# Last expert group as eight 512-row and nine 256-row blocks; convolution taps over 30 blocks; eight token buffers

## What was changed

- The last group of 14 full blocks becomes a group 7 of 8 full blocks and a group 8 of 9 blocks of 256 rows, with its own table, made after that of group 7 from what each list still holds. There are 70 blocks in all.
- Every block function takes its number of tiles (4 or 2) from `tiles(J)`. The small blocks alternate between two pairs of the four output banks. A small block still loads the whole w1 of its expert.
- The taps: nine units of 64 channels by 2 bands of 8 rows, in place of three of that form and six of 32 channels by 4 bands; they start three beats ahead of the experts and then take 4, 1 or 0 slots of a beat, depending on what else VectorE has there.
- `xn` has 8 buffers and not 6, `x1` has 2 and not 3; `zrow` lies in `n_out`; the pads are filled by a copy within DRAM.

```diff
-        QUOTA = [2 * BATCH * (g + 1) - (E - 1) for g in range(NG - 1)] + [2 * NB + E - 1]
+        QUOTA = [2 * BATCH * (g + 1) - (E - 1) for g in range(NG)]
+        QUOTA.append(QUOTA[-1] + 2 * (E - 1) + E - 1)
+        def tiles(J):
+            return ROWS if J < B0[NG] else ROWS // 2
...
         def unit_d(d):
-            if d < 3:
-                return 64 * d, 64, 0, 2
-            return 32 * (d - 3), 32, 2, 4
+            return 64 * (d % 3), 64, d // 3 * 2, 2
         def units_before(s):
-            return 3 if s < NQ + BATCH else UD
+            return 3 * ((s - NQ) // BATCH + 1)
-        slots_d = [(n, k) for n in range(n_a, n_beats) for k in (2, 4, 5)][:UD * len(TAPS_D)]
+        slots_d = []
+        for n in range(n_a - 3, n_beats):
+            if n < n_a:
+                ks = (1, 3, 5)
+            elif at(gate_at, n) is not None:
+                ks = ()
+            elif at(gate_at, n - 1) is not None or at(proj_at, n - 1) is not None:
+                ks = (5,)
+            else:
+                ks = (0, 2, 4, 5)
+            slots_d += [(n, k) for k in ks]
-        load_d_at = {0: n_a - 3, 1: n_a - 2} | {...}
+        load_d_at = {0: n_a - 6, 1: n_a - 5} | {...}
...
-            x1 = sb(p2, "x1", [128, 3, ROWS, CX])
-            XN = BATCH + 2
+            X1N = 2
+            x1 = sb(p2, "x1", [128, X1N, ROWS, CX])
+            XN = 2 * BATCH
+            def out_bank(J, t):
+                return yb[t if J < B0[NG] else (J - B0[NG]) % 2 * 2 + t]
...
                 def fill_pads():
-                        sp.dma_start(xs_dram[bass.ds(row, TOK), :].rearrange("(p t) c -> p t c", t=ROWS), zrow[:, :, :]).then_inc(st_pad, 16)
+                        sp.dma_start(xs_dram[bass.ds(row, TOK), :], xs_dram[DUMMY:DUMMY + TOK, :]).then_inc(st_pad, 16)
...
                 def block_table(g):
+                    if g < NG:
+                        ...        # as before: full blocks of each list
+                    else:
+                        link(nc.vector.scalar_tensor_tensor(out=full[:, :], in0=ran[:, g % 2, :], scalar=-float(TOK), in1=count,
+                                                            op0=ALU.mult, op1=ALU.add))
+                        link(nc.vector.tensor_tensor(tcmp[:, :, 0:nj], full[:, :, None].to_broadcast([128, E, nj]),
+                                                     k512[:, 1, None, 0:nj].to_broadcast([128, E, nj]), ALU.is_ge))
+                        link(nc.vector.reduce_sum(nbv[:, 2:2 + E], tcmp[:, :, 0:nj], AX))
...
+                    if at(gate_at, n - 2) == NG - 1:
+                        places = block_table(NG)
...
                 def first(J, k):
-                        last = nc.tensor.matmul(lb[k % 2][:, :], w[:, q, :], v[:, J % 2, :], start=(i == 0), stop=(i == 4))
+                        last = nc.tensor.matmul(lb[k % 2][:, 0:cols], w[:, q, :], v[:, J % 2, 0:cols], start=(i == 0), stop=(i == 4))
                 def second(J, k):
-                    for t in range(ROWS):
+                    for t in range(tiles(J)):
```

More of the change, by code:

```diff
@@ L899, in build, with tiles_before @@
         DUMP = H * W
-        QUOTA = [2 * BATCH * (g + 1) - (E - 1) for g in range(NG - 1)] + [2 * NB + E - 1]
+        QUOTA = [2 * BATCH * (g + 1) - (E - 1) for g in range(NG)]
+        QUOTA.append(QUOTA[-1] + 2 * (E - 1) + E - 1)
         NBLK = [q - p for q, p in zip(QUOTA, [0] + QUOTA)]
-        B0 = [sum(NBLK[:g]) for g in range(NG)]
+        B0 = [sum(NBLK[:g]) for g in range(NG + 1)]
         NJ = QUOTA[-1]
-        group_of_block = [g for g in range(NG) for _ in range(NBLK[g])]
+        group_of_block = [g for g in range(NG + 1) for _ in range(NBLK[g])]
+        def tiles(J):
+            return ROWS if J < B0[NG] else ROWS // 2
+        def tiles_before(J):
+            return sum(tiles(j) for j in range(J))
         MAXB = max(max(NBLK), NB)
@@ L955, in unit, with at @@
             return q, s, h, g, min(4, NV - 4 * s)
+        def at(table, n):
+            return table[n] if 0 <= n < n_beats else None
         UD = 9
@@ L960, in unit_d @@
         def unit_d(d):
-            if d < 3:
-                return 64 * d, 64, 0, 2
-            return 32 * (d - 3), 32, 2, 4
+            return 64 * (d % 3), 64, d // 3 * 2, 2
         def units_before(s):
-            return 3 if s < NQ + BATCH else UD
+            return 3 * ((s - NQ) // BATCH + 1)
         def stored_d(d, p):
             return sum(16 * unit_d(k)[3] for k in range(d) if k % 2 == p)
-        slots_d = [(n, k) for n in range(n_a, n_beats) for k in (2, 4, 5)][:UD * len(TAPS_D)]
+        slots_d = []
[9 more added lines that the diff above has]
+            slots_d += [(n, k) for k in ks]
+        slots_d = slots_d[:UD * len(TAPS_D)]
         tap_at = {slot: divmod(i, len(TAPS_D)) for i, slot in enumerate(slots_d)}
-        head_at = {(n, k - 1): d for (n, k), (d, i) in tap_at.items() if i == 0}
-        load_d_at = {0: n_a - 3, 1: n_a - 2} | {d: slots_d[8 * (d - 1) - 1][0] + 1 for d in range(2, UD)}
+        head_at = {((n, k - 1) if k else (n - 1, CH - 1)): d for (n, k), (d, i) in tap_at.items() if i == 0}
+        assert all(slots_d[24 * g + 23][0] < proj_at.index(NQ + BATCH * g) - 1 for g in range(3))
+        load_d_at = {0: n_a - 6, 1: n_a - 5} | {d: slots_d[8 * (d - 1) - 1][0] + 1 for d in range(2, UD)}
         store_d_at = {slots_d[8 * d + 7][0] + 1: d for d in range(UD)}
-        def at(table, n):
-            return table[n] if 0 <= n < n_beats else None
         p2 = ExitStack()
@@ L1098, in build @@
             ex_in, ex_ok = sem("ex_in"), sem("ex_ok")
-            u_ok, ri_ok = sem("u_ok"), sem("ri_ok")
-            st_x1 = [sem(f"st_x1{p}") for p in range(3)]
+            u_ok = sem("u_ok")
+            st_x1 = [sem(f"st_x1{p}") for p in range(X1N)]
             rt_v, msk_ok, pf_t, pf_ok, idx_ok, gate_ok, tb_ok, st_pad = (sem(s) for s in ("rt_v", "msk_ok", "pf_t", "pf_ok", "idx_ok", "gate_ok", "tb_ok", "st_pad"))
@@ L1114, in build, with second_done, bank_user @@
             ot_t, oa_ok, ob_ok = (sem(s) for s in ("ot_t", "oa_ok", "ob_ok"))
-            Y_INC = CH - 1 + ROWS
             N_C2 = 16
             N_PAD = 4
-            def second_done(J, k, t=ROWS - 1):
-                return Y_INC * J + (k + 1 if k < CH - 1 else CH + t)
+            def second_done(J, k, t=0):
+                return (CH - 1) * J + tiles_before(J) + (k + 1 if k < CH - 1 else CH + t)
+            def out_bank(J, t):
+                return yb[t if J < B0[NG] else (J - B0[NG]) % 2 * 2 + t]
+            def bank_user(J, t):
+                if J <= B0[NG]:
+                    return J - 1, t
+                return J - 2, t + (2 if J == B0[NG] + 1 else 0)
             def chunk_free(eng, J, k):
@@ L1136, in added @@
             def added(eng, J):
-                eng.wait_ge(st_y[J % YN], PER_BLOCK * (J // YN + 1))
+                eng.wait_ge(st_y[J % YN], 16 * sum(tiles(j) for j in range(J % YN, J + 1, YN)))
             blk = p2.enter_context(nc.Block())
@@ L1255, in _ @@
                 own = w_dw[2 * C:3 * C].rearrange("c a y x -> c (a y x)")
-                for m, d0, nd in ((64, 0, 3), (32, 3, 6)):
-                    for b in range(128 // m):
-                        sp.dma_start(wtap[b * m:b * m + m, d0:d0 + nd, :], own.rearrange("(j p) k -> p j k", p=m)).then_inc(ld_wt, 16)
+                for b in (0, 1):
+                    sp.dma_start(wtap[64 * b:64 * b + 64, :, :], own.rearrange("(j p) k -> p j k", p=64)).then_inc(ld_g, 16)
                 for n in range(n_beats):
@@ L1357, in add_block @@
                     if J == B0[group_of_block[J]]:
-                        for p in range(3):
-                            pool.wait_ge(st_x1[p], 16 * ((BATCH * (group_of_block[J] + 1) + 2 - p) // 3))
-                        if J == B0[NG - 1]:
+                        for p in range(X1N):
+                            pool.wait_ge(st_x1[p], 16 * ((BATCH * min(group_of_block[J] + 1, NG) + X1N - 1 - p) // X1N))
+                        if J == B0[NG]:
                             pool.wait_ge(st_pad, 16 * (N_PAD + E))
@@ L1412, in chunk @@
                 def chunk(J, k):
-                    c = CH * J + k
+                    c, cols = CH * J + k, 128 * tiles(J)
                     if k == 0:
@@ L1419, in chunk @@
                     wait(act, hl_ok, c - 2)
-                    nc.scalar.activation(hf[:, k % 3, :], lb[k % 2][:, :], ACT.Gelu, bias=b1_col[:, bass.ds(exp_of[J] * CH + k, 1)]).then_inc(gelu, 1)
+                    nc.scalar.activation(hf[:, k % 3, 0:cols], lb[k % 2][:, 0:cols], ACT.Gelu, bias=b1_col[:, bass.ds(exp_of[J] * CH + k, 1)]).then_inc(gelu, 1)
                     act.wait_ge(gelu, c + 1)
                     chunk_free(act, J, k)
-                    nc.scalar.activation(hh[:, k % 3, :], hf[:, k % 3, :], ACT.Copy).then_inc(hh_ok, 1)
+                    nc.scalar.activation(hh[:, k % 3, 0:cols], hf[:, k % 3, 0:cols], ACT.Copy).then_inc(hh_ok, 1)
                 def own_head(d):
```

(50 more changed lines are left out.)

87 lines of the change are left out of this document (46 added, 41 removed).

## The computation

```python
def reference(x, ...):
    x = x + _L0_conv_ref(_ln_c(x), ...)          # LN, 1x1 conv to q, k, v, 3x3 depthwise, channel attention, projection
    t = _to_tokens(x)                            # (1, 16384, 192)
    t = t + _L0_ffn_ref(_ln_t(t), ...)
    return _from_tokens(t, x)

def _L0_ffn_ref(x, gate_w, gate_b, w1, b1, w2, b2):
    probs = jax.nn.softmax(jnp.einsum('bsd,de->bse', x, gate_w) + gate_b, axis=-1)      # 4 experts
    topk_vals, topk_idx = jax.lax.top_k(probs, 2)
    mask = jnp.sum(jax.nn.one_hot(topk_idx, 4, dtype=probs.dtype), axis=-2)
    masked = probs * mask
    masked = masked / (jnp.sum(masked, axis=-1, keepdims=True) + 1e-09)
    h = jax.nn.gelu(jnp.einsum('bsd,edh->ebsh', x, w1) + b1[:, None, None, :], approximate=False)  # 768 hidden
    y = jnp.einsum('ebsh,ehd->ebsd', h, w2) + b2[:, None, None, :]
    return jnp.einsum('bse,ebsd->bsd', masked, y)
```

## Where the time went without the edit

| what | value |
|---|---|
| measured, median of 3 (lowest to highest) | 1963.62 us (1956.53 to 1964.63) |
| the profiled execution, its own time | 1967.4 us |
| span of the profile | 1965.6 us |
| TensorE busy | 1796.5 us, 91% |
| weight loads of TensorE busy (overlap the products) | 1479.3 us, 75% |
| VectorE busy | 1430.3 us, 73% |
| ScalarE busy | 1257.6 us, 64% |
| GpSimd busy | 1142.4 us, 58% |
| DMA, mean over the span | 184 GB/s |
| accumulating stores of GpSimd | 268, from 813.3 to 1884.5 us |

### One profiled run, no edit

How to read it: one execution, slowest core, us unless ns; L and a number is a source line. 1 busy time by engine, 2 the same in 40 slices (tenths; PEclk the granted TensorE clock), 3 DMA queues, 4 the chain that set the end, 5 groups by cost and what they waited for, 6 DMA issues and landing times.

```text
span 1965.6 us, 34921 instructions
## 1 busy us (share of the span) xinstructions
PE 1796.5 (91%) x9638; PEld 1479.3 (75%) x9638; DVE 1430.3 (73%) x3442; ACT 1257.6 (64%) x2445; POOL 1142.4 (58%) x1083
## 2 busy tenths in 40 slices
PE   4999999999987966899999999999999999999956
PEld 3666666666655755779889889899898888888844
DVE  3988999899876556698888887766766655555522
ACT  3888888888864322556756666666667666766622
POOL 3777666766751036677766767666676775444320
PEclk9999999999987987899999999999999999999977
DMA  4464533322205977588978888788887887666579
GB/s 96 148 167 125 152 95 95 96 89 89 82 24 162 286 231 258 170 236 232 250 208 249 243 234 240 211 229 217 220 223 199 237 213 193 156 180 165 124 201 329
DMA packets 247902, 361.21 MB, mean 184 GB/s; under 512 B 28788, under 2 KB 180468, under 8 KB 247732
## 3 DMA queue, kind: packets, MB, share of 16 engines
q1 hardware_dynamic: 186868, 282.37, 47.7%
q0 software_dynamic: 50880, 60.59, 15.4%
q10 hardware_dynamic: 9984, 16.26, 2.3%
HBM read 222.80 MB, written 136.32 MB: 183 GB/s over the span
## 4 chain that ended last, share of the span: by engine, by line
PE 52%; DVE 6%; DMA 5%; issue 2%; POOL 2%; ACT 1%; SPq 0%; DVEq 0%; POOLq 0%; ACTq 0%
PE bank L1935 21%; PE bank L1951 15%; PE bank L1952 7%; PE bank L1978 3%; DMA xn<-acc_scratch 3%; PE bank L1970 3%; PE bank L1918 2%; POOL xs_scratch L1351 2%; DMA xs_scratch<-xn,idx 1%; DVE hl L1887 1%; DMA hf<-v_scratch 1%; PE bank L2000 1%; DVE stat L1562 1%; DVE n_out L1539 1%; DVE yo L1771 1%
## 5 line engine op out<-in xcount | busy, mean ns | idle before, releaser
L1366 POOL DMA_INDIRECT acc_scratch<-yo,tix x268 | 438.7, 1637 | 301.4 <-DVE yo L1776 233.2
L1935 PE MATMUL bank<-x_all,w1b 128*128 128x512 f32 x2010 | 550.9, 404 | 1.0 <-ACT hf L1420 1.0
L1951 PE MATMUL bank<-w_hl,hh 128*128 x1608 | 499.3, 362 | 21.2 <-DVE hl L1887 13.5
L1420 ACT ACTIVATE hf<-bank,b_col 128x512 f32<-128x512 f32 x402 | 276.3, 687 | 341.2 <-PE bank L1935 341.1
L1887 DVE TENSOR_TENSOR hl<-hf,hh 128x512 fp32r<-128x512 f32 x402 | 276.7, 689 | 229.2 <-ACT hh L1423 227.7
L1952 PE MATMUL bank<-w_hl,hl 128*128 x1608 | 404.7, 252 | 0.0
L1935 PEld LDWEIGHTS bank<-x_all,w1b 128*128 128x128 f32 x2010 | 351.2, 190 | 54.9 <-ACT hf L1420 1.4
L666 DVE SCALAR_TENSOR_TENSOR bank<-zwin,wdw,bank 128x512 f32<-128x512 f32 (+2 forms) x462 | 336.4, 735 | 49.9 <-PE bank L766 41.3
L1951 PEld LDWEIGHTS bank<-w_hl,hh 128*128 128x128 f32 x1608 | 303.5, 189 | 59.8 <-issue 28.5
L1351 POOL DMA_INDIRECT xs_scratch<-xn,idx x256 | 276.0, 1078 | 90.2 <-issue 74.4
L1952 PEld LDWEIGHTS bank<-w_hl,hl 128*128 128x128 f32 x1608 | 307.8, 191 | 18.1
(11 more groups left out here) (264 smaller groups left out, 2903.2 us busy)
## 6 DMA issues: line engine op xcount, KB each, us to landing
w1b<-w1s_scratch SPq DMA_DIRECT2D x134, 768.0 KB, 4.9
xs<-xs_scratch SPq DMA_DIRECT2D x67, 522.0 KB, 6.1
xtok_scratch<-xtok SPq DMA_DIRECT2D x32, 384.0 KB, 2.9
xtok<-xtok_scratch SPq DMA_DIRECT2D x32, 384.0 KB, 7.4
acc_scratch<-x SPq DMA_DIRECT2D x32, 384.0 KB, 5.6
xn<-acc_scratch SPq DMA_DIRECT2D x32, 384.0 KB, 5.8
xc_a<-in_x_dram SPq DMA_DIRECT2D x32, 256.0 KB, 2.8
out_dram<-x ACTq DMA_DIRECT2D x32, 256.0 KB, 4.8
```

The lines of the kernel that those rows point to most:

```text
L1366: nc.gpsimd.indirect_dma_start(acc_dram, bass.IndirectOffsetOnAxis(ap=tix[:, J % 4, t:t + 1], axis=0), yo[:, J % YN, t, :], None, compute_ ...
L1420: nc.scalar.activation(hf[:, k % 3, :], lb[k % 2][:, :], ACT.Gelu, bias=b1_col[:, bass.ds(exp_of[J] * CH + k, 1)]).then_inc(gelu, 1)
L1935: last = nc.tensor.matmul(lb[k % 2][:, :], w[:, q, :], v[:, J % 2, :], start=(i == 0), stop=(i == 4))
L1951: nc.tensor.matmul(yb[t][:, 0:2 * C], hh[:, k % 3, cols], w, start=(k == 0), stop=False, skip_group_check=True)
```

## On the chip

Change in run time: -1.3%.

The kernel after takes 1938.21 us (median; 1935.69 to 1942.41), the kernel before 1964.12 us (1956.53 to 1966.98) beside it. The ratio is 0.9869, 95% interval 0.9848 to 0.989: 26 us or 1.3% faster. The profiled executions differ by 32.1 us in span (1965.6 and 1933.5).

A forecast was written before the change was run, and what follows sets the result against it. TensorE alone was taken to bind late in the expert stage, and to wait for VectorE from 850 to 1150 us. 1963.6 - 14 (small group) - 9 (taps) = 1941 us, 8 in 10 between 1922 and 1957 us.

The forecast's parts named there:

- The small group: End of expert stage: six full blocks, 89 us, become nine small ones of 8.3 us, 75 us; gain 14 us.
- Transfers close to binding: Small blocks of the last group: w1's 5.2 us stays, the other 4.7 us halve; 7.6 us of transfers each.
- The spread taps: 850 to 1150 us: TensorE loses about 18 us waiting for VectorE; spreading taps takes half back, 9 us.
- The buffers: Eight token buffers and two x1 buffers: counted as nothing in the sum.
- The way to the other side: Small blocks at 10 us or more, earlier taps lengthening beats before the experts by 11 us: about 1975 us; slower: 0.07.

## Review

### Why the prediction was right, and which of its terms were not

The main cause of the 26 us is the smaller last group, 13 to 15 us of them: six full blocks of 14.9 us gave way to nine blocks of 256 rows of mostly 7.4 to 7.6 us, so that the stretch from the first block of the last 14 to the last product fell from 209.0 to 189.4 us. 4.3 us of that were given back after the last product. With the small group undone and all else kept the kernel took 1953.8 us (0.9944 of the time before). This rest, some 11 us, comes from the spread taps of the depthwise convolution and the two more token buffers together, almost all in the first five beats of the experts (a beat is one expert block with what runs in between): 100.1 to 89.3 us.

The total was right, and its largest term rightly placed. That it was hit within 3 us is in part luck: the small group's term holds two errors that cancel, and the 9 us put down to the taps alone are the size of what taps and buffers bring together.

- **Total.** 1941 us was forecast, within 1922 to 1957 us, and 1938.2 us measured (1942.3 us in a later session).
- **The small group, forecast -14 us.** It is 13 us by the kernel that has the small group but the taps three per beat and six buffers (1950.5 us, ratio 0.9932 with 0.9912 to 0.9952), and 15.3 us by the trace (-19.6 and +4.3). The size was right by two errors that cancel. The first is the block. It was taken as 8.3 us, between half a full one (7.4) and 9.0 us from its 58 weight loads at 0.155 us. Half a full one was right: small blocks that nothing delays take 7.4 us, and all nine some 70 us in place of the 75 forecast (189.4 us less eight full blocks of 14.9 to 15.0 us). Five of the products with w1 take 1.19 us with 512 columns and 0.62 us with 256, and the other products of a block are half as many. The 0.155 us was busy time in a stretch where loads overlap products and have slack; loads can start 0.108 to 0.112 us apart, 58 of them are 6.4 us (an estimate from these starts), so they do not set the 7.4 us. With the first products cut to 128 columns a product still took 0.111 us where 256 columns take 0.118, and the blocks stayed at 7.3 to 7.4 us. The second error is the end: it was not seen that GpSimd's accumulating stores fall behind the small blocks. One block's must land before the next block's start; two take 3.7 us to issue, and the landing was waited for as long as 6.3 us while w1 kept the DMA engines at a share of 0.86 to 0.95. So the last store started 10.9 us after the last product and not 6.7 us, and TensorE stood for 18.2 us, where it had been 13.9 us. With a third of w1 per small block the last store started 4.2 us after the last product, and TensorE stood for 11.5 us.
- **Transfers close to binding, forecast 7.6 us per small block.** Near, but they did not bind: with a third of w1 the typical small block stayed at 7.4 us, and only the single late ones (8.5 or 8.8 us) went away. The main cost of the transfers was in the landing of the stores, behind the last product.
- **The spread taps, forecast -9 us as half of 18 us lost from 850 to 1150 us.** For the order chosen this was too high. With eight buffers in both, spreading the taps took the kernel from 0.9897 to 0.9877 or 0.9869 of the time before, 4 to 5.5 us, at the edge of the noise; with six buffers 0.1%, which is not resolved. From block 5 to block 53 the gain was 1.5 us. The gate and table beats fell from 19.3, 19.5 and 18.6 us to 16.6, 17.7 and 15.2 us, but most projection beats rose from 17.6 to 18.4 us, because a tap at sub-step 0 stands ahead of the expert output on VectorE, and TensorE's products of sub-step 2 wait for the banks that this output frees. With those taps one place later and VectorE as busy as before, the beats took 17.7 us, blocks 5 to 53 took 776.3 us and not 784.8 us, and the kernel 1931.5 us (ratio 0.9826). Against the 786.3 us of the kernel before that is 10 us: the 9 us were there to be had, and the tap at sub-step 0 spent most of them.
- **The buffers, counted as nothing.** This step failed. Back at six, the kernel took 1951.0 us (0.9922) against 0.9877 and 0.9869. The kernel before had shown the wait, VectorE's normalise waiting for scatters to land and free a buffer around the first expert beats (750 to 880 us; total, times, longest):

```profile
DVE xn L1578 <- DMA xs_scratch<-xn,idx: 16.7, 3, 7.0
```

It was passed over. Taken alone the buffers shorten the first five beats by only 2 us (97.7 to 95.6 us), since VectorE then waits 18.3 us for GpSimd in place of the DMA; with the taps spread they shorten them by 9 us (98.1 to 89.4 us). That the two help each other rests on single profiles; the medians agree in sign but do not resolve it. The combined term of taps and buffers, with the small group undone, is 10.5 us (0.9944).
- **The way to the other side, small blocks of 10 us and earlier taps that cost 11 us.** Neither came. ScalarE's 256-column GELU took 0.47 us, 0.69 us at 512, so its fixed part is large, but six chunks still fit into 7.5 us; and with eight buffers the spread taps, nine of them ahead of block 0, cost at most some 4 us there (block 0 begins at 781.3 us with the old taps, at 779.6 and 785.2 us with the new).

What stays open: how the 11 us of taps and buffers divide, beyond the signs above; why the closing stage took 76.0 us behind the small blocks with a third of w1 and 72.2 or 73.2 us in the kernel after; why block 0 begins up to 5 us apart in profiles of the same kernel, and whether two `x1` buffers in place of three cost anything, which was not tried.

### What to carry to other kernels

Halving a block halves its time as long as its products stay longer than the floor between two of them: here 256 columns (0.118 us) were just above it, 128 (0.111 us) on it. Find that floor from the distance of the starts in the trace, not from the busy time of overlapping loads, and check the chain of dependent stores behind a block too, since it must fit into the shorter block under the higher transfer rate. Filler work on an engine with slack belongs behind the operation that frees a bank for the busy engine, even where the engine's share does not change. Count waits that look off the path one by one in the stretch where the busy engine stands idle: removing one may only rename it until the next one in line is removed as well.

### What the runs showed of the hardware that was not expected

- In a row of five, a first product of the expert blocks (float32r, one 128x128 weight load each) took 0.23 us with 512 columns, 0.118 us with 256 and 0.111 us with 128, from start to start at full granted clock. A weight load of 128 columns shows as 0.19 us in the profile, and still loads start 0.108 to 0.112 us apart: they overlap, so neither their mean duration nor their busy share (29.82 us of 30) says that they bind.
- On ScalarE and VectorE halving the columns does not halve the time: from 512 to 256, GELU 0.69 to 0.47 us, the copy into the split 0.63 to 0.42 us, VectorE's subtraction 0.69 to 0.42 us.
- The accumulating indirect store keeps its issue time (1.56 us) whatever the traffic, but the wait for its landing went from at most 3.7 us at a DMA share of 0.63 to 6.3 us at 0.86. From the start of the last one to the first turn that reads the sum it was 7.0 to 7.2 us in all twelve profiles.
